# Zero multiplications, an earlier comparison and halved transfers of x in an eight-layer transformer kernel

## What was changed

- Layer 3's head: PE does ten multiplications of zeros, 128x128 by 128x512, after the first group's `slots`, and six in place of four after `map_weights`. They write a PSUM bank that nobody reads then.
- The first group: DVE does `hot_turned(0)` ahead of the loop over the groups, and `one_hot(3)` behind the low parts of y of group 0.
- x is loaded in two halves of 4 tiles, with a semaphore each, and its statistics for layer 0 are taken half by half. The result is stored in two halves, each after the last addition to its tiles.

```diff
-        s_x = sem("s_x")
+        s_x = [sem("s_x0"), sem("s_x1")]
...
-            sp.dma_start(x[:, :, :], x_in).then_inc(s_x, 16)
+            for h in range(2):
+                c = slice(4 * h, 4 * h + 4)
+                sp.dma_start(x[:, c, :], x_in[:, c, :]).then_inc(s_x[h], 16)
...
-            sp.wait_ge(ln_var, LAYERS + 1)
-            sp.dma_start(out, x[:, :, :]).then_inc(s_out, 16)
-            sp.wait_ge(s_out, 16)
+            for h in range(2):
+                sp.wait_ge(s_acc, emptied(7, len(EXPERTS[7]) - 1, h))
+                sp.dma_start(out[:, 4 * h:4 * h + 4, :], x[:, 4 * h:4 * h + 4, :]).then_inc(s_out, 16)
+            sp.wait_ge(s_out, 32)
...
+                def busy(count):
+
+                    for _ in range(count):
+                        nc.tensor.matmul(bank[0][:, :], zeros16[:, 0:P], zeros16[:, :], start=True, stop=True,
+                                         skip_group_check=True)
+
                 pe.wait_ge(s3_hot, CHUNKS)
                 slots(0, 2, SLOTS, 2, 3).then_inc(s3_slot, 1)
+                busy(10)
                 turn_weights()
                 pe.wait_ge(s3_hot, CHUNKS * 2)
                 slots(1, 3, SLOTS, 2, 3).then_inc(s3_slot, 1)
                 map_weights()
-                for _ in range(4):
-                    nc.tensor.matmul(bank[0][:, :], zeros16[:, 0:P], zeros16[:, :], start=True, stop=True,
-                                     skip_group_check=True)
+                busy(6)
...
+                hot_turned(0)
                 for q in range(QUADS):
...
-                    hot_turned(q)
-                    if q + 3 < QUADS:
+                    if q:
+                        hot_turned(q)
+                    if q and q + 3 < QUADS:
                         one_hot(q + 3)
                     for c in range(CHUNKS):
                         dve.wait_ge(s3_yh, CHUNKS * q + c + 1)
...
+                    if q == 0:
+                        one_hot(3)
...
-            dve.wait_ge(s_x, 16)
-            measure(0, 0, NT)
+            for h in range(2):
+                dve.wait_ge(s_x[h], 16)
+                measure(0, 4 * h, 4 * h + 4)
...
-            nc.vector.memset(small[:, 7, 0:1], 0.0).then_inc(ln_var, LAYERS + 1 - NLAYERS)
```

## The computation

```python
x = x + tanh(g_xattn[0]) * L0_xattn(layernorm(x), token_ids, ctx, ctx, ctx)
x = x + tanh(g_ffn[0])   * L0_ffn(layernorm(x), gate_w, Wg, Wu, Wd, cWg, cWu, cWd)
x = x + tanh(g_xattn[1]) * L1_xattn(layernorm(x), ctx, Wq, bq, Wkv, bkv, Wp, bp)
x = x + tanh(g_ffn[1])   * L1_ffn(layernorm(x), gate_weight, gate_up, down, old_to_new)  # layer 3: top 8, CAP = 96
x = x + tanh(g_xattn[2]) * L2_xattn(layernorm(x), mask, ctx, Wq, Wk, Wv, Wo, gate)
x = x + tanh(g_ffn[2])   * L2_ffn(layernorm(x), gate_w, w_gate, w_up, w_down)
x = x + tanh(g_xattn[3]) * L3_xattn(layernorm(x), ctx)
x = x + tanh(g_ffn[3])   * L3_ffn(layernorm(x), w_gate, w_gate_up, w_down, w_sh_gate_up, w_sh_down)
```

## Where the time went without the edit

| | |
|---|---|
| time, median of 3 executions | 1492.61 us (1489.76 to 1495.16) |
| the profiled execution's own time | 1497.93 us |
| its span, first to last instruction | 1496.1 us |
| mean granted clock of TensorE | 0.790 |
| busy PE / DVE / ACT / POOL | 85% / 79% / 51% / 51% of the span |
| chain that ended last, by engine | PE 46%, DVE 29%, POOL 9%, ACT 5%, DMA 5%, issue 5% |

### One profiled run, no edit

The page is one execution under the profiler, slowest core; times in us unless marked ns, Lnnn a source line. Parts: engine busy times, 40 slices in busy tenths (PEclk is TensorE's granted clock), DMA queues, the critical chain, the costliest instruction groups (busy, mean ns, idle before and its releaser), DMA issues.

```text
span 1496.1 us, 30690 instructions
## 1 busy us (share of the span) xinstructions
PE 1264.7 (85%) x11452; PEld 775.4 (52%) x11452; DVE 1184.5 (79%) x2410; ACT 757.5 (51%) x1457; POOL 762.6 (51%) x727
## 2 busy tenths in 40 slices
PE   5878999999996999875699864888888989992898
PEld 3554555555563333234588742555555655561555
DVE  7858777777769999978788679888888767659784
ACT  4442222222225988873244345898998842331432
POOL 5444676766621015000323337898898928772262
PEclk9989999999997555558599995555555589995899
DMA  6121111111012999991477525998988811110010
GB/s 219 40 78 32 43 42 53 42 53 42 31 36 43 179 178 176 177 186 41 106 210 194 142 51 104 150 151 148 149 145 155 127 61 42 54 49 25 12 33 28
DMA packets 350670, 143.14 MB, mean 96 GB/s; under 512 B 328912, under 2 KB 331472, under 8 KB 349776
## 3 DMA queue, kind: packets, MB, share of 16 engines
q1 hardware_dynamic: 347232, 132.88, 42.9%
q0 software_dynamic: 1728, 4.72, 1.2%
q10 hardware_dynamic: 1584, 3.86, 0.8%
HBM read 59.09 MB, written 2.10 MB: 41 GB/s over the span
## 4 chain that ended last, share of the span: by engine, by line
PE 46%; DVE 29%; POOL 9%; ACT 5%; DMA 5%; issue 5%; SPq 1%; ACTq 0%; POOLq 0%; DVEq 0%
PE s_all L864 31%; DVE small L2254 7%; PE bank L864 6%; POOL c_hi L773 3%; POOL c_lo L773 2%; PE s_all L1258 2%; POOL c_hi L771 2%; PE s_all L1073 2%; DMA sel<-c_lo 2%; DVE stats L1795 1%; DVE small L2257 1%; PE bank L1073 1%; PE s_all L978 1%; DVE ffbuf L2096 1%; DVE xn L1808 1%
## 5 line engine op out<-in xcount | busy, mean ns | idle before, releaser
L620 POOL TENSOR_TENSOR w_hi<-w_in,ws_col 128x768 f16<-128x768 f32 (+1 forms) x76 | 109.0, 1434 | 275.9 <-PE bank L864 266.9
L864 PE MATMUL s_all<-xt_hi,w_hi 128*128 128x512 f16 x576 | 173.0, 382 | 18.2 <-DVE ffbuf L2065 7.1
L2067 DVE TENSOR_TENSOR hid_lo<-ffbuf,hid_hi 128x512 f16<-128x512 f32 x80 | 142.3, 1778 | 56.4 <-ACT hid_hi L1505 56.4
L621 POOL TENSOR_SCALAR w_in<-w_in 128x768 f32<-128x768 f32 (+1 forms) x76 | 183.3, 2412 | 0.0
L1505 ACT ACTIVATE hid_hi<-ffbuf 128x512 f16<-128x512 f32 x80 | 50.4, 630 | 247.8 <-DVE ffbuf L2065 247.8
L864 PE MATMUL s_all<-xt_lo,w_hi 128*128 128x512 f16 x576 | 173.1, 383 | 0.0
L864 PE MATMUL s_all<-xt_hi,w_lo 128*128 128x512 f16 x576 | 172.6, 382 | 0.0
L1643 ACT ACTIVATE ag<-s_all,small 128x1024 int16<-128x1024 f32 x128 | 154.0, 1203 | 24.5 <-DVE small L2257 13.5
L2254 DVE TENSOR_REDUCE small<-s_all 128x1 f32<-128x1024 f32 x128 | 155.5, 1215 | 7.8 <-PE s_all L1258 7.8
L1258 PE MATMUL s_all<-ag 32*128 32x512 f16 x256 | 131.4, 616 | 12.7 <-ACT ag L1643 8.0
L624 POOL TENSOR_TENSOR w_lo<-w_in,w_hi 128x768 f16<-128x768 f32 (+1 forms) x76 | 125.7, 1654 | 6.3
(11 more groups left out here) (390 smaller groups left out, 3223.0 us busy)
## 6 DMA issues: line engine op xcount, KB each, us to landing
w_in<-in_w_blocks SPq DMA_DIRECT2D x76, 384.0 KB, 3.0
w_in<-in_w_experts SPq DMA_DIRECT2D x48, 320.0 KB, 4.3
region<-in_w_attn SPq DMA_DIRECT2D x4, 512.0 KB, 11.0
sel<-in_k_sel ACTq DMA_DIRECT2D x1, 1280.0 KB, 5.9
ag<-ag SPq DMA_TRANSPOSE x66, 3.4
x<-in_x_in SPq DMA_DIRECT2D x1, 1024.0 KB, 5.0
region<-in_ctxt SPq DMA_DIRECT2D x1, 1024.0 KB, 9.6
ffbuf<-in_mask ACTq DMA_DIRECT2D x1, 1024.0 KB, 5.4
```

The lines of the kernel that those rows point to most:

```text
L620: nc.gpsimd.tensor_tensor(hi, w, ws_col[:, 0:1].broadcast_to([P, used]), ALU.mult).then_inc(s_g, 1)
L621: nc.gpsimd.tensor_scalar(w, w, WS, None, ALU.mult).then_inc(s_g, 1)
L864: m = nc.tensor.matmul(outp, lhs, rhs, start=(first and n == 0), stop=(last and n == len(steps) - 1), skip_group_check=True)
L2067: nc.vector.tensor_tensor(hid_lo[:, h, :], hid[:, h, :], hid_hi[:, h, :], ALU.subtract).then_inc(s_hl, 1)
```

## A guess before measuring

Three places changed, all taken to lie on the path to the end: -2.1 - 1.7 - 0.5 - 1.1 - 1.7 = -7.1 us, less 0.6 us absorbed, gives -6.5 us: 1486.1 us, range 1481.5 to 1490.8 us.

## On the chip

The kernel needs nearly the same time, 0.28% less.

| | before | changed |
|---|---|---|
| time, median | 1492.8 us (15 executions, 1488.3 to 1495.9) | 1487.1 us (15 executions, 1485.5 to 1492.2) |
| ratio to before | 1 | 0.9972, 95% interval 0.9960 to 0.9984 |
| span of the profiled execution | 1496.1 us | 1484.3 us |

The ratio is 4.2 us (2.4 to 6.0), the medians differ by 5.7 us. The two profiled spans differ by 11.8 us, over twice as much, so that most of what a plain comparison of the two traces shows is not the change.

What follows compares the result with a forecast made beforehand.

Steps and rivals of the forecast that it cites:

- The wait for the low parts: Layer 3, after the second group's gate_up: PE's 2.28 us idle for DVE's low parts of y nearly vanishes, -2.1 us.
- The clock's fall behind the idle time: Layer 3, 741 to 751 us: without idle time the ten microseconds take 6.6, 3.4 us less; half counted, -1.7 us.
- The zeros in the head: Layer 3's head: zeros fill PE's idle time, may bring full clock to first gate_up, 1 to 2 us; counted 0.5 us.
- The load of x: Kernel start: half of DVE's 2.71 us of statistics done by the time x's second half lands, -1.1 us.
- The store: Kernel end, 4.25 us after the 1 MB store's issue: a second half of 0.5 MB alone saves 1.7 us.
- What later waits absorb: No place named: 0.6 us taken off the summed gain of 7.1 us for later waits.

## Review

### Why the prediction was right in its main step, and where it was off

I had forecast 1486.1 us (1481.5 to 1490.8), 6.5 us faster; it came out at 1487.1 us, 4.2 us faster by the ratio of 0.9972 (0.9960 to 0.9984), 5.7 by the medians.

The main cause of the gain is DVE's new order in layer 3's first group; the halved transfers of x at the two ends come close behind, and the added zeros gave nothing that shows. In the trace of before PE had idled 2.28 us, after the second group's gate_up, until DVE had made a comparison (1.27 us), one-hots (2.10 us) and then the low parts of the first group's result y. PE waits for these before its first combine, in which it adds y back to the tokens. From the first gate_up to the third it was 25.9 us there, and 25.1 and 24.3 us in two more kernels with the old order (the added zeros alone, the halves of x alone). With the new order it was 22.8 us (the order alone), 21.4 (order and zeros), 22.2 (the whole change) and 21.6 (the whole change with zeros in the last wait): 3.1 us less in the mean, and no overlap. Not all of it stays. From the third gate_up to the last combine these four took 104.0 to 106.6 us, the three others 103.4 to 104.0 (in the last of the four about 1.0 of its 105.2 us are its own zeros). The halves give 0.6 us at the start and 1.3 us at the end, in the two traces of the whole change and of before.

The times can't tell the shares. Both edits of layer 3 together gave 0.9982 (0.9963 to 1.0001), 2.7 us, the order alone 0.9985 (0.9966 to 1.0005), 2.2 us, and the halves of x alone 0.9991 (0.9971 to 1.0011), 1.3 us: 2.7 and 1.3 add up to 4.0 us for the 4.2 measured, though each is within its interval of nothing. That the order did more than the halves is argued, from 3.1 us of the stretch against 1.9 us at the ends, and from these sums.

Step by step:

- **The wait for the low parts, forecast 2.1 us: right.** With the order alone PE began the first combine 14.06 us after the first gate_up, instead of 16.18: 2.1 us, although its clock was lower (0.67 for 0.71). Over all the kernels it was 13.7 to 14.7 us with the new order and 15.7 to 16.2 with the old. The 2.28 us of idle time are those of one trace: where PE's second gate_up ran at 1.2 GHz it ended later and only 0.9 to 1.2 us were left, but DVE set the start of the combine all the same.
- **The clock's fall behind the idle time, 3.4 us, of which I counted 1.7: the mechanism was right, the full size was too large.** With the old order, and zeros in the idle time, PE's combine began as late but PE stayed busy, the clock held at 2.4 GHz, and the stage behind took 6.89 us, instead of 9.72 in the trace of before and 9.05 and 8.55 in the two others: the fall costs 1.7 to 2.8 us. The whole change got 1.2 us of them (8.50 us), as PE was idle there for 1.4 us again (7.13 us busy of 8.50). I had taken off half for two reasons, and both came, if not in every kernel. One was that PE might wait for the third group's rows: 0.59 us of the 1.4, and 1.77 us with the order alone, end 0.09 us after the last recorded landing of these rows. The other was that the fall might move: with order and zeros together it came at the second gate_up, and again at 806 us. The remaining pause (0.79 us) lies among matmuls of one chunk, between which the program has no wait. What holds PE there stays open.
- **The zeros in the head, 0.5 us: wrong step.** I had counted on the full clock reaching the first gate_up. With the zeros alone it did, 3.5 us after its start instead of 8.4, and the time was 1.0005 of before (0.9987 to 1.0023). What the step left out is that DVE, and not PE, sets the start of the second gate_up, by the low parts of its weights: 9.53 us after the first, for 9.69 before. PE then waited 1.56 us instead of 0.44, the clock fell behind that, and the second gate_up took 3.44 us for 2.33. In the whole change PE waited the same 1.56 us, and the clock held. An early rise is not the zeros' alone either: with the halves of x alone it came 2.9 us after the first gate_up's start.
- **The load of x, 1.1 us: too large.** DVE's statistics began at 5.27 us instead of 5.84, and then ran through all eight tiles: the gain is 0.57 us in this trace, 0.84 and 0.78 in two others with halves. I had taken half of DVE's 2.71 us as hidden, as if the first half landed well ahead; it lands only 0.6 to 0.8 us sooner than the whole did.
- **The store, 1.7 us: mechanism right, size off.** From the last addition to the end it is 3.1 us instead of 4.4, in all three traces with halves against five without: 1.3 us. If that is the cost of half a megabyte, 1.8 us of the 4.4 do not depend on the size; this is an estimate from the two tails. The Trainium skill's page "DMA: Bandwidth & Descriptors", section "Anatomy of one DMA — SWDGE (gpsimd) path", gives about 2.0 us of fixed cost, for transfers issued from GpSimd; this one is issued from SyncE, and the estimate of 1.8 us is near it.
- **What later waits absorb, 0.6 us: too small, and of another kind.** At the end of layer 3 the last combine again comes behind an idle time, of 2.1 us, in all kernels that leave it empty. In the trace of before the clock held and it took 2.78 us for its first half; in the whole change's it fell to 1.2 GHz and took 4.19. From there to the next norm it was 9.99 us for 8.45. With that wait filled with zeros it was 8.46 us again. So the clock took back 1.5 us, but not because of the change: of the seven kernels that left this idle time empty, four had the fall (the whole change, order alone, zeros alone, both) and three had not (before, halves alone, and the one with the first idle time filled). Whether this is chance or goes with the shift of a few microseconds can't be told from one trace each.

Added up from the trace of the whole change against that of before, it is 2.4 us for the wait, 1.2 for the clock behind it, nothing for the zeros, 0.6 for the load and 1.3 for the store, less 1.5 at the last combine: 4.0 us, where the ratio gives 4.2. That these two agree so well is luck, as the same stages moved by 1 to 3 us between traces in which nothing of theirs was changed. The 6.5 us of the forecast lay above them for the clock, the zeros, the load and the store, each counted 0.4 to 0.5 us too high, and for what is absorbed, counted 0.9 us too low.

The Trainium skill's page "TensorE: Matmul & The Clock Gate", section "What's actually happening", says that the gate sets the clock by how busy PE has been recently, and that it has two levels only. The traces agree: the clock stands at 1.00 or 0.50, and a stage kept its clock when its idle time was filled.

The two profiled executions differ by 11.8 us, and reading that as the change would have been wrong. By stages it is 0.6 (start), 2.3 (layer 0), 1.8 (layers 1 and 2), 1.5 (layer 3), 2.0 (layers 4 and 5), 0.0 (layer 6), 2.3 (layer 7 up to its last addition) and 1.3 us (store). Only the first, fourth and last are places of the change, 3.3 us in sum. Layer 0 took 67.4 to 68.3 us in all seven other kernels, with x whole or in halves, and 70.1 in the trace of before alone. Layer 4, which no edit touches, took 346.8 to 351.1 us over the eight traces. In layer 7 it is the clock, in the same 15 us from its norm on. Before, the order alone, and the whole change:

```profile
1385.24:1400.24 15.00, 11.15 (x84) 6.93 (x85) 7.28 (x34) 6.79 (x11) 0.00 (x0) 0.61 0.01 2
```

```profile
1379.85:1394.85 15.00, 11.15 (x85) 6.97 (x86) 7.49 (x34) 6.79 (x11) 0.00 (x0) 0.62 0.01 2
```

```profile
1377.08:1392.08 15.00, 11.02 (x95) 7.25 (x96) 8.23 (x35) 7.79 (x13) 0.00 (x0) 0.83 0.01 2
```

From that norm to the last addition it was 106.2 to 106.5 us in the traces of all seven other kernels, and 104.1 us in this one trace of the whole change; nothing in the diff acts there.

### What to carry to other kernels

Where an engine waits for the last of several things that another makes in program order, first make what is waited for and then what is needed later: it adds no work, and if the waiting engine is TensorE, the wait is paid twice, once as time and once as clock (2.1 us, and 1.7 to 2.8 us, here). Zeros are worth their place in an idle time directly ahead of dense work, where the clock is high and about to be lost, but count what they delay: eight of them in the last wait saved 1.5 us of clock and started the combine about 1.0 us late. Ahead of a stage whose pace another engine sets, a sooner clock only turns into a longer wait; here it ran into 1.56 us of idle time and was lost again in four kernels of five. And when the change is worth 0.3%, compare the stretch that it acts on in several traces, and stages that it can't reach as a control, before putting the difference of two spans down to it.

### What the runs showed of the hardware that I had not expected

- An idle time of 2.1 us was followed by a fall of the clock in four kernels and not in three others, with the same work on both sides of it; the same instructions took 2.78 us or 4.19 to 4.45 us.
- Layer 3 with unchanged code took 180.5 us in one kernel's trace and 177.5 in another's, and executions of one and the same kernel spread over 6 us and more, without any difference in the work.
- An idle time of 1.55 to 1.56 us, ahead of the second gate_up, was followed by a fall of the clock in four of the five kernels that had it: 3.40 to 3.83 us for the same matmuls that took 2.33 us in the fifth, the whole change.
- PE paused for 0.59 and 1.77 us ahead of the third gate_up, and the view named no releaser, though PE went on 0.09 us after a landing that its code waits for. Such a pause is not proof that nothing was waited for. The clock fell for 3.4 us behind the longer of the two, and not behind the shorter.
